# A merged unit list for each engine, and the filler matmuls taken out

### What does this kernel compute?

```python
x = _layernorm(x + _L0_attn_ref(x, ...))          # layernorm, 8 heads of 8, l2-normed q and k, causal softmax, w_out
x = _layernorm(x + _L0_xattn_ref(x, ctx, ctx, projection))  # exp features of q and k: rf_q @ (rf_k.T @ V), normalised
x = _layernorm(x + _L0_ffn_ref(x, ...))           # silu(gate) * up, 352 wide; inputs and weights
                                                  # rounded to FP4 in blocks of 16
x = _layernorm(x + _L1_attn_ref(x, ...))          # one head of 128, full softmax, a layernorm of its own
x = _layernorm(x + _L1_xattn_ref(x, ctx, ctx, ...))  # 16 heads of 8 with rope, window of 64
x = _layernorm(x + _L1_ffn_ref(x, ...))           # router: the best of 8 experts of 128x128
```

### Which lines change?

MERGE becomes four strings, one for each engine, and `run` takes the engine's name. Each string still interleaves the same four sequences, so the units of one sequence keep their order, and an engine's own work is the same except for the fillers. `fill` and its eight uses go, together with the waits that stood between the fillers.

```diff
-MERGE = (
-    "0001100000apa0aa1a1paa1aa1aa11aa1appaaapappp0aaaa0paaaa0aaaa0aa0a10110101101010010000000110010000011"
-    "1000111001101001101101011110101101100110000011001101011101101100111010110010111011")
+MERGES = {
+    "pe": (
+        "00100p0010paa00aaaa1a1aa1aaa1aa1apaa1a1apaaapappaapaa0a00aa0aaa01011100111000100010010101000p1000001"
+        "0011110010010101101110011011101111110001010010100101001101110100110011011011011110"),
+    "dve": (
+        "a0001100000a1p0p111a11a1ppppppa0p00001aaa0a110a1a01011a111000001010a010a00a0000001a0101001011010aa10"
+        "11110aa001aaa111101111100110010a00a011aaa0010a11110110010a110a01a01101100101111a01"),
+    "act": (
+        "0001000100aaa0aa1paa1aap1aaa1aa01aa1a1paapaaapappaapa1a0a0aaaa0001110001101100p10a010010010000000101"
+        "0011010100010111011111001111111011110000001101000110010111011010100101010111101011"),
+    "pool": (
+        "0000p00p011110a00a1aaaaaaaaaa11aa1aap1aaaapaaa1aa0a1aaa00aaa101p0011001100a100001000011100p0p000101p"
+        "001p011011010011110100101111011001011100011011110011100110000010110001110110111011"),
+}
-def order():
+def order(merge):
...
-    return [next(ahead[c]) for c in MERGE]
-ORDER = order()
+    return [next(ahead[c]) for c in merge]
+ORDERS = {engine: order(merge) for engine, merge in MERGES.items()}
...
-        def run(steps):
-            for unit, b in ORDER:
+        def run(engine, steps):
+            for unit, b in ORDERS[engine]:
...
-            def fill(o, n, start=False):
-                for _ in range(n):
-                    mm(o, identb[:, :], identb[:, :].unsqueeze(1).broadcast_to([P, o.shape[-1] // P, P]), start=start)
... in qkv
-                if b == 0:
-                    pe.wait_ge(identb_ready, 1)
-                    fill(PS[:, 0, :], 13, start=True)
... in perf_o
-                if b == 0:
-                    fill(bank(0, 2), 6)
-                    pe.wait_ge(rstd_ready[1], 2)
-                    fill(bank(0, 2), 3)
... in quant_T
-                if b == 0:
-                    fill(bank(0, 3), 6)
... in up
-                if b == 0:
-                    for n in range(2):
-                        fill(bank(1, 2), 5)
-                        pe.wait_ge(h_done[b], n + 1)
-                    fill(bank(1, 2), 3)
... in down
-                    if b == 0 and t == 3:
-                        pe.wait_ge(h_done[1], 2)
-                        fill(bank(1, 1), 4)
-                    if b == 1 and t == 3:
-                        pe.wait_ge(e1_ready[0], 4)
-                        fill(bank(0, 3), 6)
... in x_s
-                    if b == 0:
-                        pe.wait_ge(e1_ready[1], 4)
-                        fill(bank(1, 1), 6)
-                    else:
-                        fill(bank(0, 2), 6)
```

More of the change, by code:

```diff
@@ L414, in self_T @@
                 add_row(b, 3, XBE, "beta")
-            run({"out_p": rstd_of(1), "perf_o": rstd_of(2), "d3": rstd_of(3), "self_h": rstd_of(4),
+            run("pool", {"out_p": rstd_of(1), "perf_o": rstd_of(2), "d3": rstd_of(3), "self_h": rstd_of(4),
                  "norm4_end": rstd_of(5), "x_p": rstd_of(6), "norm7": rstd_of(7),
@@ L618, in _ @@
             turned = lambda k: lambda b: evacuate_T(b, k)
-            run({"norm0": norm0, "norm0_end": norm0_end, "xn_T": xn_T, "qkv": qkv, "l2": l2, "parts0": parts(0), "parts1": parts(1), "qk_T0": qk_T(0), "qk_T1": qk_T(1), "att": att,
+            run("act", {"norm0": norm0, "norm0_end": norm0_end, "xn_T": xn_T, "qkv": qkv, "l2": l2, "parts0": parts(0), "parts1": parts(1), "qk_T0": qk_T(0), "qk_T1": qk_T(1), "att": att,
                  "prep_a": prep_a, "prep_b": prep_b, "prep_c0": lambda _: prep_c(0), "prep_c1": lambda _: prep_c(1),
@@ L960, in norm7 @@
                 norm(b, 7, held(HS[3])(b), lambda t: dve.wait_ge(yb_ready[b], t + 1))
-            run({"norm0": norm0, "norm0_end": norm_scale(0, held(X[0]), XN), "l2": l2, "parts0": parts(0), "parts1": parts(1), "qk_T0": qk_T(0), "qk_T1": qk_T(1), "prep_b": prep_b,
+            run("dve", {"norm0": norm0, "norm0_end": norm_scale(0, held(X[0]), XN), "l2": l2, "parts0": parts(0), "parts1": parts(1), "qk_T0": qk_T(0), "qk_T1": qk_T(1), "prep_b": prep_b,
                  "prep_w0": lambda _: prep_w(0), "prep_w1": lambda _: prep_w(1), "prep_w2": prep_w2, "prep_e": prep_e, "out_T": out_T,
@@ L1331, in expert @@
                 return unit
-            run({"xn_T": xn_T, "qkv": qkv, "qk_T0": qk_T(0), "qk_T1": qk_T(1), "att": att, "flush": flush, "prep_a": prep_a, "prep_b": prep_b,
+            run("pe", {"xn_T": xn_T, "qkv": qkv, "qk_T0": qk_T(0), "qk_T1": qk_T(1), "att": att, "flush": flush, "prep_a": prep_a, "prep_b": prep_b,
                  "prep_c0": lambda _: prep_c(0), "prep_c1": lambda _: prep_c(1), "prep_d": prep_d, "out_T": out_T,
```

### What does the profiler show before the change?

One profiled execution on the slowest core, in us unless ns is written; L12 is line 12 of the kernel. 1 busy time (PEld: TensorE's weight loads), 2 busy tenths in 40 slices (PEclk: granted clock), 3 DMA queues, 4 the chain that ended last, 5 costly groups with the idle time before them and its releaser, 6 DMA issues.

```text
span 231.4 us, 2853 instructions
## 1 busy us (share of the span) xinstructions
PE 167.1 (72%) x876; PEld 88.7 (38%) x876; DVE 154.6 (67%) x529; ACT 100.2 (43%) x239; POOL 83.4 (36%) x146
## 2 busy tenths in 40 slices
PE   0673598799599995579399488757655896779930
PEld 0522152354333351334258254523333554535410
DVE  2668977776293146969779679786895345549881
ACT  3556537845557624153155214234434107245451
POOL 2423305422045303021557576464023020045882
PEclk9999959797999999889859958997999569999995
DMA  6930000000000000000000000000000000000003
GB/s 190 290 87 1 0 3 1 0 0 0 3 0 3 3 0 0 0 0 3 0 0 0 1 1 0 3 0 0 0 0 3 0 1 0 3 0 0 0 0 91
DMA packets 3025, 3.98 MB, mean 17 GB/s; under 512 B 169, under 2 KB 2602, under 8 KB 2883
## 3 DMA queue, kind: packets, MB, share of 16 engines
q1 hardware_dynamic: 3011, 3.80, 5.7%
HBM read 3.28 MB, written 0.52 MB: 16 GB/s over the span
## 4 chain that ended last, share of the span: by engine, by line
DVE 39%; PE 38%; POOL 8%; ACT 7%; issue 5%; DMA 1%; POOLq 0%; ACTq 0%; DVEq 0%
PE PS L974 31%; PE PS L981 6%; DVE stats L649 4%; POOL rstd L352 4%; DVE even L682 3%; PE PS L1024 2%; DVE ha L675 2%; DVE hq L683 2%; DVE odd L871 2%; DVE mv L652 2%; DVE mxx L901 2%; POOL hq L388 2%; DVE odd L279 2%; DVE even L904 1%; POOL PR L391 1%
## 5 line engine op out<-in xcount | busy, mean ns | idle before, releaser
L365 POOL TENSOR_SCALAR_AFFINE_SELECT PR<-PR 128x256 f32<-128x256 f32 x32 | 14.4, 455 | 37.2 <-ACT PR L500 37.1
L974 PE MATMUL PS<-PR,odd 128*32 128x512 f32 (+3 forms) x128 | 26.0, 488 | 0.8 <-POOL PR L365 0.6
L500 ACT ACTIVATE PR<-PS 128x1024 f32<-128x1024 f32 (+3 forms) x32 | 21.8, 703 | 8.7 <-PE PS L974 8.7
L349 POOL TENSOR_SCALAR veps<-mv 128x4 f32<-128x4 f32 x14 | 3.2, 229 | 58.9 <-DVE mv L652 58.9
L981 PE MATMUL PS<-cst,even 128*90 128x128 f32 (+1 forms) x56 | 10.5, 324 | 11.9 <-ACT even L582 4.7
L433 ACT ACTIVATE even<-PS 128x384 f32<-128x384 f32 (+4 forms) x24 | 11.4, 496 | 17.7 <-PE PS L981 17.7
L974 PE MATMUL PS<-identb 128*128 128x512 bf16 x63 | 17.8, 427 | 0.6 <-POOL rstd L352 0.4
L974 PE MATMUL PS<-we,xtbuf 128*128 128x512 f32 x32 | 16.4, 591 | 0.0
L352 POOL TENSOR_TENSOR rstd<-veps,mhalf 128x4 f32<-128x4 f32 x14 | 14.5, 1039 | 1.2
L974 PE MATMUL PS<-wguT,xtbuf 128*128 128x352 f32 x32 | 12.4, 540 | 2.2 <-ACT even L543 1.5
L981 PE MATMUL PS<-cst,odd 128*128 128x128 f32 (+1 forms) x32 | 5.6, 317 | 11.2 <-DVE odd L670 7.1
(11 more groups left out here) (196 smaller groups left out, 398.2 us busy)
## 6 DMA issues: line engine op xcount, KB each, us to landing
wm<-wmid_dram SPq DMA_DIRECT2D x1, 1075.0 KB, 7.2
xbuf<-x_dram SPq DMA_DIRECT2D x2, 256.0 KB, 3.7
we<-wexp_dram SPq DMA_DIRECT2D x1, 512.0 KB, 11.1
out_dram<-hbuf SPq DMA_DIRECT2D x2, 256.0 KB, 2.3
wg<-wgu_dram SPq DMA_DIRECT2D x1, 352.0 KB
ebf<-ebias_dram SPq DMA_DIRECT2D x1, 260.0 KB
cst<-consts_dram SPq DMA_DIRECT2D x1, 217.5 KB, 3.1
wd<-wdn_dram SPq DMA_DIRECT2D x1, 176.0 KB, 8.9
```

Of the source, the lines that this page charges most:

```text
L365: nc.gpsimd.affine_select(out=p, in_=p, pattern=[[0, 2], [1, P]], compare_op=ALU.is_ge, fill=0.0, base=0, channel_multiplier=-1).then_inc( ...
L500: nc.scalar.activation(PR[:, n % SLOTS, :, 0:w], PS[:, 2 * (n % 2):2 * (n % 2) + 2, 0:w], ACT.Exp, scale=8.0).then_inc(exp_done, 1)
L974: return nc.tensor.matmul(out_, lhsT, rhs, start=start, stop=stop, skip_group_check=True)
```

### How fast was the old version?

| | |
|---|---|
| time, median of 3 runs | 232.21 us (231.25 to 233.67) |
| profiled execution: its time | 233.08 us |
| profiled execution: its span | 231.4 us |
| TensorE matmuls busy | 167.1 us (72%), 876 instructions |
| VectorE busy | 154.6 us (67%), 529 instructions |
| ScalarE busy | 100.2 us (43%), 239 instructions |
| GpSimd busy | 83.4 us (36%), 146 instructions |
| mean granted TensorE clock | 0.893 of full |
| chain that ended last, by engine | VectorE 39%, TensorE 38%, GpSimd 8%, ScalarE 7%, issue 5% |
| the 63 fillers | 17.8 us busy, 427 ns each |

### What was expected?

The chain of waits was taken to run mostly through TensorE up to about 80 us, then through VectorE, with GpSimd and TensorE between. The terms -4 - 1 - 3 + 1.5 + 0.5 = -6 us gave 226 us, range 220 to 232.

### Did it help?

Run time went down by 5.7%.

The changed kernel took 223.34 us (median of 4 runs, 218.89 to 230.70) against 231.95 us before (median of 4 runs, 231.25 to 233.67). Executions of one and the same kernel differ here by up to some 12 us with TensorE's granted clock (0.85 in the 218.89 and 219.06 us, 0.81 and 0.82 in the 230.70 and 227.61 us), so the ratio is taken over undisturbed executions only: 0.943, 95% interval 0.934 to 0.952, which is 13 us less.

A forecast was written before the change was run, and what follows sets the result against it.

The forecast's parts named there:

- FP4 stage: Between the attention and the windowed attention: TensorE's 3.76 us wait ahead of `hT0.0` filled by `quant_T.1` and `gate.1`, 3 us won.
- 4 us of idle time: Attention stage, up to about 80 us: attention units put ahead of TensorE's three waits, 4 of 5.35 us won.
- 1 us of clock: TensorE's 5 us at clock 0.50 behind the wait before `xn_T.1`: part at full clock, at most 2.5 us, 1 counted.
- three holes of TensorE: Attention stage: TensorE idle 2.51 us before the transposes of `xn_T.1`, 1.60 before `qk_T0.1`, 1.24 before `out_T.0`.
- the first hole: Attention stage: TensorE's 2.51 us idle before the transposes of `xn_T.1`, followed by 5 us at clock 0.50.
- 1.5 and 0.5 us: Fillers gone: work behind the 13 in one wait at half clock, 1.5 us lost; the other fillers, 0.5 us lost.
- The other side: All stages: uncovered waits drop the clock, chain work at 110 to 200 us up to twice as long; 235 us; slower: 0.13.

### Why was the prediction too small?

Predicted were 226 us, 6 us less than before, with 220 to 232 as the range. The measured ratio says 13 us less (0.943, 0.934 to 0.952). The direction was right and the size was off by a factor of two. It would have been off by more without 3 us that were counted for the FP4 stage and did not come.

**The main cause.** The gain is a matter of order. In the kernel before all engines walk one list, and each keeps ready units behind one that waits; with lists of their own they fill such waits. In the one trace of each, two places carry it: the first attention stage ends 10.35 us earlier (69.59 instead of 79.94 us), and the start of batch 1's windowed attention follows that of batch 0 by 13.98 instead of 19.56 us. The way between the two got 1.81 us longer. With the new order up to the end of the attention only, the attention ended at 70.35 us and the kernel took 0.968 of the time before (0.961 to 0.975). With the old order only from the windowed attention on, the second step went back to 19.50 us and the ratio to 0.979 (0.970 to 0.989). The fillers are not the cause: the old list without them ran at 1.004 (0.999 to 1.009). That it takes a list for each engine, and not only a better single one, is less well shown: one single list with the attention units first ran at 1.022 (1.013 to 1.032), other single lists were not run, none at all for the windowed attention, and no run changed the list of one engine alone.

**Attention stage, predicted 4 us of idle time and 1 us of clock.** The mechanism was right, both terms were mis-sized. The idle time I took from three holes of TensorE, 5.35 us together; 4.65 of it went. Over the whole stage TensorE's idle time fell from 10.12 to 3.99 us: the small waits between the named ones counted 1.5 us more. The larger miss is the clock. Busy time fell by 4.22 us, 3.6 without 0.66 us of transposes that moved behind the stage. I had counted 1 us for one half-clock stretch behind the first hole, but with the holes closed TensorE kept full clock from 26.4 us to the end of the stage. Part of this may not be the order's: under the old list without the fillers the attention ended at 77.78 us in its one trace, which leaves 8.2 of the 10.35 us between it and the changed kernel. The Trainium skill, "TensorE: Matmul & The Clock Gate", section "What's actually happening", says that the gate's ratio is set by how busy the engine has recently been; this trace agrees, with a mean clock of 0.55 in the 8.1 us behind 6.39 us of idleness and 1.00 in the 43.2 us of nearly closed work that follow.

**FP4 stage, predicted 3 us.** This step failed. It counted a wait of 3.76 us, in which TensorE stood ahead of batch 0's `hT0`, as won when batch 1's `gate` goes first. `gate.1` did come first, at 29.0 instead of 36.2 us from the attention's end. But the wait only fell to 2.51 us, a new one of 3.73 us stands ahead of `hT2.0`, and batch 0's self-attention began 52.20 instead of 51.71 us behind the attention. The wait was not on the path: in the kernel before, the chain that ended last runs through VectorE, GpSimd and ScalarE from 85 to 131 us, without a piece of TensorE. VectorE has no less to do there, busy 40.1 instead of 37.7 us in these 52 us. Two runs bear it out. With the fillers left under the new lists `gate.1` came 2.5 us later, and the way to batch 0's windowed attention was 82.34 us against 82.12. With the old order in this stage, behind the new one in the attention, it was 81.35 us. The row at 116.17 us that the prediction reads as `up.1` is `gate.1`; `up.1` begins at 121.06 us.

**The windowed attention, not in the prediction at all.** This term stood at nothing without a reason: behind the FP4 stage no engine's order was read. It is 5.58 us, and it has two parts. VectorE's `norm4_end.1` moved ahead of batch 0's score maxima, and the input of batch 1's transposes (`x_T.1`) begins 13.23 instead of 17.12 us after `x_T.0`, 3.89 us sooner. TensorE's `x_T.1` moved ahead of batch 0's `x_oB`, which waits for ScalarE, and starts 0.75 instead of 2.44 us after that input begins, 1.69 us sooner. Between these two kernels the order ahead of `x_T.0` differs too. With the old order put back only from there on, the same two parts were 4.25 and 1.27 us, and VectorE waited 4.30 us for the scores with `norm4_end.1` ready behind them. The Trainium skill, "PSUM — Partial Sum Buffer", section "Engine vs sequencer instructions", states that the queues of ScalarE, VectorE and GpSimd are strict FIFO; the trace agrees, since work that was ready at 158.53 us stood behind this 4.30 us wait until 166.50 us.

**The fillers, predicted to cost 1.5 and 0.5 us when gone.** Likely too much. The first transposes did go from 1.07 to 1.89 us, and with the old list the second weighted sum ended 2.0 us later. But it ran into a hole that existed anyway, and the next transposes started only 0.17 us later. The old list without fillers was 0.4% off, which is 0.9 us with an interval of -0.3 to 2.0; the 2.0 us of the prediction are its end.

**The other side, 235 us by a clock that drops in every stage.** The clock did drop, though not in every stage: 0.65 in the mean of 80 to 100 us, where it was 0.91 before, but 1.00 against 0.84 at 120 to 140 us. Over the whole execution TensorE's work other than fillers took 152.5 instead of 149.3 us, less than the order gave. What stays open is whether the fillers would still help under the new lists. With them the way from `x_T.1` to the last matmul was 39.57 instead of 42.27 us, and the four executions took 216.1 to 220.6 us against 218.9 to 230.7, in separate series and without an interval.

### What carries over to other kernels?

Where engines work from static lists, look in the timeline of every engine for a wait that has ready work standing behind it, VectorE's as well as TensorE's, and give an engine an order of its own where one order for all can't have both. Size such a gain by the idle time of the whole stage on the engine that leads it, and add what a closed stretch gives back in clock. A hole of an engine that is not on the chain can be worth nothing, as the 3.76 us of TensorE were here. Units moved from one wait into another may only move the hole: the one list that put the attention units first had new holes of 2.56 and 1.16 us and was no faster than before (1.022).

### What was not expected of the hardware?

The same kernel meets a different clock from one execution to the next: the kernel before took between 230.74 and 240.06 us on one chip at mean clocks between 0.90 and 0.82. The granted clock of the records can also miss a fall. In the kernel with the new lists up to the attention's end it reads 1.00 for 20 to 40 us, though the sixteen transposes at 22.89 us take 1.89 us. They take as long in the changed kernel at a recorded 0.55, and 1.07 us in the kernel before at 1.00. Durations of equal instructions are the surer sign. And half clock followed a short hole: in the kernel before TensorE was idle for 2.51 us and then ran from 28.6 to 35 us at 0.50.
